# Hadamard evictions of one half moved from ScalarE to VectorE, and repeated semaphore waits kept in the program

### What is the reference?

```python
x = _layernorm(x + attn(x, Wq, Wk, Wv, Wo))          # causal within a segment of 1024
# feed-forward part:
h = fwht(x * SU_ug) / SCALE                          # fwht: normalized Walsh-Hadamard transform
up = h @ W_up.T * (Wscale_ug[:INTER] * SCALE)
gate = h @ W_gate.T * (Wscale_ug[INTER:] * SCALE)
h = fwht(silu(gate) * up * SU_dp) / SCALE
x = _layernorm(x + h @ W_down.T * (Wscale_dp * SCALE))
```

### Which lines change?

The record of what each engine has already waited for is removed, so that every wait that the program asks for is issued, also one whose value the engine has seen before. And the eviction of the 128-point transform for tokens 0 to 511 goes from ScalarE (`copy`) to VectorE (`tensor_copy`), with the waits that belong to it.

```diff
     def __init__(self):
         self.ops = {k: [] for k in self.KEYS}
         self.last = {}
-        self.hi = {k: {} for k in self.KEYS}
-
-    def _wait_h(self, eng, semh, val):
-        key = id(semh)
-        if self.hi[eng].get(key, -1) >= val:
-            return
-        self.hi[eng][key] = val
-        self.ops[eng].append(
-            (lambda e, _s=semh, _v=val: e.wait_ge(_s, _v), None, 0))
 
     def add(self, eng, fn, sem=None, k=1):
         if eng in self.SELF_ORDER and eng in self.last:
             lsem, lval = self.last[eng]
-            self._wait_h(eng, lsem, lval)
+            self.ops[eng].append(
+                (lambda e, _s=lsem, _v=lval: e.wait_ge(_s, _v), None, 0))
...
     def wait(self, eng, sem, val):
         if val is None:
             raise RuntimeError("wait target is None")
-        self._wait_h(eng, sem.h, val)
+        self.ops[eng].append(
+            (lambda e, _s=sem.h, _v=val: e.wait_ge(_s, _v), None, 0))
...
             if t_i >= 2:
-                P.wait("t", s_sc, z1ev0[t_i - 2])
+                P.wait("t", s_ve, z1ev0[t_i - 2])
             z1h0[t_i] = P.add("t", lambda t, _t=t_i: t.matmul(
                 pB[:, (_t % 2) * 512:(_t % 2) * 512 + 512], hadU,
                 xp0[:, _t % 2, :], start=True, stop=True), s_pe)
-            P.wait("s", s_pe, z1h0[t_i])
+            P.wait("v", s_pe, z1h0[t_i])
             jj = t_i // 2
             if jj >= 2 and t_i % 2 == 0:
-                P.wait("s", s_z[jj % 2], z1out0[jj - 2])
-            z1ev0[t_i] = P.add("s", lambda s, _t=t_i: s.copy(
+                P.wait("v", s_z[jj % 2], z1out0[jj - 2])
+            z1ev0[t_i] = P.add("v", lambda v, _t=t_i: v.tensor_copy(
                 out=zb6[:, (_t // 2 % 2) * 2 + (_t % 2), 0:512],
-                in_=pB[:, (_t % 2) * 512:(_t % 2) * 512 + 512]), s_sc)
+                in_=pB[:, (_t % 2) * 512:(_t % 2) * 512 + 512]), s_ve)
             if t_i % 2 == 1:
-                P.wait("y", s_sc, z1ev0[t_i])
+                P.wait("y", s_ve, z1ev0[t_i])
...
             if j == 0:
                 P.wait("t", s_pre, PRE_T)
-                P.wait("t", s_sc, z1ev0[15])
+                P.wait("t", s_ve, z1ev0[15])
```

### What does the profiler show before the change?

The page is one execution under the profiler, slowest core; times in us unless marked ns, Lnnn a source line. Parts: engine busy times, 40 slices in busy tenths (PEclk is TensorE's granted clock), DMA queues, the critical chain, the costliest instruction groups (busy, mean ns, idle before and its releaser), DMA issues.

```text
span 2432.3 us, 23103 instructions; the slowest of 8 cores (2423.7 to 2432.3 us)
## 1 busy us (share of the span) xinstructions
PE 2021.4 (83%) x8816; PEld 839.6 (35%) x8816; DVE 468.5 (19%) x753; ACT 524.8 (22%) x553; POOL 178.0 (7%) x287
## 2 busy tenths in 40 slices
PE   3877768866548739999999999999994799999991
PEld 1322222221112204444444444444441344444440
DVE  0222222222252140111111111111113300000005
ACT  0044444445522221111111111111113200000000
POOL 1000001110000000000000000000000000000004
PEclk9999988976668859999999999999997999999995
DMA  8321122320006424555555555555555444444433
GB/s 124 62 35 30 32 35 44 61 35 0 1 9 113 87 69 70 96 87 96 88 95 96 95 90 93 91 91 91 99 95 198 124 77 72 77 71 77 71 51 138
DMA packets 60090, 186.32 MB, mean 77 GB/s; under 512 B 5552, under 2 KB 13872, under 8 KB 57936
## 3 DMA queue, kind: packets, MB, share of 16 engines
q0 software_dynamic: 37968, 134.51, 35.6%
q1 hardware_dynamic: 21152, 47.19, 5.3%
q10 hardware_dynamic: 864, 3.15, 0.3%
HBM read 289.85 MB, written 29.36 MB: 131 GB/s over the span
## 4 chain that ended last, share of the span: by engine, by line
PE 77%; DVE 9%; ACT 7%; DMA 4%; issue 3%; DVEq 0%; ACTq 0%; POOL 0%; SPq 0%; POOLq 0%
PE pS L1010 18%; PE pA L1121 9%; PE pA L994 9%; PE pB L1121 9%; PE pB L994 9%; PE pA L403 4%; PE pB L575 3%; PE pS L603 2%; PE pA L838 2%; PE pA L480 2%; ACT esb L635 2%; DMA scrA<-zscratch 2%; DMA wring<-wk 1%; ACT esb L640 1%; PE pA L339 1%
## 5 line engine op out<-in xcount | busy, mean ns | idle before, releaser
L1010 PE MATMUL pS<-big,wring 128*128 128x512 bf16 x2048 | 452.5, 379 | 0.0
L1010 PEld LDWEIGHTS pS<-big,wring 128*128 128x128 bf16 x2048 | 200.4, 98 | 241.6
L994 PE MATMUL pA<-big,wring 128*128 128x512 bf16 x1024 | 228.3, 381 | 1.6 <-ACT big L937 1.6
L971 ACT CAST scrA<-pS 128x1024 bf16<-128x1024 f32 x64 | 64.8, 1013 | 760.8 <-PE pS L963 760.8
L994 PE MATMUL pB<-big,wring 128*128 128x512 bf16 x1024 | 226.2, 379 | 0.0
L1121 PE MATMUL pA<-big,wring 128*128 128x512 bf16 x1024 | 224.1, 381 | 2.5 <-ACT big L1089 2.5
L1121 PE MATMUL pB<-big,wring 128*128 128x512 bf16 x1024 | 222.4, 379 | 0.0
L603 PE MATMUL pS<-big,scrA 64*128 64x512 bf16 (+3 forms) x384 | 81.9, 396 | 80.6 <-ACT esb L635 37.3
L994 PEld LDWEIGHTS pA<-big,wring 128*128 128x128 bf16 x1024 | 100.6, 98 | 124.6 <-issue 5.2
L1121 PEld LDWEIGHTS pA<-big,wring 128*128 128x128 bf16 x1024 | 99.9, 98 | 126.3 <-issue 8.2
L994 PEld LDWEIGHTS pB<-big,wring 128*128 128x128 bf16 x1024 | 100.2, 98 | 120.8
(11 more groups left out here) (154 smaller groups left out, 1470.4 us busy)
## 6 DMA issues: line engine op xcount, KB each, us to landing
wring<-wu POOLq DMA_DIRECT2D x64, 512.0 KB, 5.2
wring<-wg POOLq DMA_DIRECT2D x64, 512.0 KB, 5.3
wring<-wd POOLq DMA_DIRECT2D x64, 512.0 KB, 5.2
wring<-wo POOLq DMA_DIRECT2D x32, 512.0 KB, 6.4
zscratch<-scrA SPq DMA_DIRECT2D x32, 512.0 KB, 6.6
wring<-wq POOLq DMA_DIRECT2D x16, 512.0 KB, 6.2
scrA<-zscratch SPq DMA_DIRECT2D x8, 1024.0 KB, 5.6
scrB<-zscratch SPq DMA_DIRECT2D x8, 1024.0 KB, 5.4
```

Source lines behind the costliest of these rows:

```text
L971: zev[m] = P.add("s", lambda s, _ps=psGz, _m=m: s.copy(out=zb6[:, (_m // 2 % 2) * 2 + (_m % 2), :], in_=_ps[:]), s_sc)
L994: i = t.matmul(_ps[:, nh * 512:(nh + 1) * 512], w3[:, k, :], b4[:, k, nh * 512:(nh + 1) * 512], start=(k == 0), stop=(k == 15))
L1010: i = t.matmul(_ps[:, nh * 512:(nh + 1) * 512], w3[:, k, :], b4[:, k, nh * 512:(nh + 1) * 512], start=(k == 0), stop=(k == 15))
```

### How fast was the old version?

| What | Value |
|---|---|
| Times of two runs | 2434.7 and 2640.25 us |
| The profiled execution | 2434.09 us |
| Its span on the slowest core | 2432.3 us |
| TensorE matmul busy | 2021.4 us (83%) |
| ScalarE busy | 524.8 us (22%) |
| VectorE busy | 468.5 us (19%) |
| TensorE in the chain that ended last | 77% |
| 720 to 790 us: TensorE, VectorE, ScalarE busy | 49.18, 22.01, 15.08 us |
| Granted TensorE clock, 720 to 790 us | 0.84 |
| Granted TensorE clock, mean over the span | 0.911 |

### What was predicted before the run?

TensorE was taken to set the pace in the second half of the output projection. 2434 + 12 (eviction moved) + 3 (repeated waits in attention) = 2449 us, range 2439 to 2466.

### Faster or slower?

The kernel now needs 0.64% more time.

The kernel with both parts of the change takes 2455.14 us (median of 11 executions), the kernel before 2435.35 us (median of 10). The ratio is 1.0064, with a 95% interval of 1.0052 to 1.0077: 15.6 us slower (12.7 to 18.8 us, each times 2435.35 us).

A forecast was written before the change was run, and what follows sets the result against it.

The forecast's parts named there:

- That VectorE has no slack when TensorE comes to the transforms: Output projection, second half: VectorE ends both pre-scales at 746.49, TensorE reaches the transforms at 746.44; the second pre-scale would wait.
- 1.5 us in each of eight steps, 12 us: Output projection, second half: the second transform starts near 748.2 instead of 746.8, adding 1.5 us per step, 12 us.
- All on the path: Output projection loop: all 12 us lengthen the kernel; what ScalarE sheds was hidden under the projection and gives nothing back.
- The repeated waits, 3 us, a fifth of two hundred on TensorE in attention: Attention: some two hundred extra waits on TensorE, about 0.07 us each where exposed, perhaps a fifth exposed: 3 us.
- That they are hidden in the feed-forward part: Feed-forward part: the repeated waits hide under matmuls of 3 us and more.
- The rival, a clock that falls in the loop and all waits lying bare, 2502 us: Output projection loop and attention: lower clock 20 us, bare waits 35 us, about 2502 us; chance 0.05 for over 2% slower.

### Why was the prediction right in its total and wrong in three of its terms?

The prediction was 2449 us with a range of 2439 to 2466, against 2434 us before: 15 us more. Measured were 15.6 us more (ratio 1.0064) and a median of 2455.14 us. The total is right by luck, as errors of its terms cancel: one loss was sized too small, one gain was denied, and the other loss was put at half of what it is.

The measured loss has two causes of about equal size. With the eviction moved and no repeated waits the kernel took 7.3 us more (4.4 to 10.2), and with the repeated waits and the eviction left on ScalarE 6.8 us more (4.4 to 9.0). The two make 14.1 us and account for the 15.6 us within the intervals.

The cause of the first loss is the order of work on VectorE in the loop of eight steps of the output projection, each with two 128-point transforms: the eviction of a step's first transform stands ahead of the pre-scale of its second, and TensorE waits for that pre-scale. It costs 13.9 us in the loop, of which 7.3 us are left in the kernel's time. With the eviction on VectorE but both pre-scales ahead of both evictions the kernel took the time of before (ratio 0.9996, 0.9986 to 1.0007), and with the eviction left on ScalarE but the second pre-scale held until the first eviction it was 8.0 us slower, like the move itself with 7.3 us. It is neither the engine nor its slower cast (0.69 against 0.59 us). The second loss lies in the 848 waits on values already seen, at 0.1 us each where an engine stands at one; its term below has the numbers.

Point by point:

- That VectorE has no slack when TensorE comes to the transforms, and that the second pre-scale falls behind the first eviction: right. The measured order and the idle time of TensorE are the forecast ones.
- 1.5 us in each of eight steps, 12 us: somewhat small. A step went from 5.87 to 7.50 us with the eviction alone moved, 1.63 us more. The forecast had the eviction start at the end of the first transform; in fact 0.24 us lay between them (the transform starts at 769.38 and lasts 0.39 us, the cast starts at 770.01), and 0.15 us in place of 0.1 between the second pre-scale and its transform (770.81 and 0.35 us, then 771.31). Rounding up hid a part of this. Over the stretch it was 13.9 us, the last 0.9 us of it in the first projection of the loop at the lower clock (5.94 us against 5.00), and 14.2 us with the repeated waits.
- "All on the path", and that nothing comes back: this is the step that failed. The 13.9 us lost in the loop became 7.3 us in the time. Of the difference 4.2 us are seen: the trip through HBM that follows the loop went from 12.0 to 7.8 us. With steps of 5.9 us a weight load is still under way for 2.2 to 4.4 us after the last store is issued, and the first load back is issued 0.5 to 2.4 us behind the next weight load. With steps of 7.5 us the first figure is 0.6 to 1.9 us, and the load back is issued 0.4 to 0.9 us ahead of the weight load. With the kernel before and two of those weight loads cut short the trip took 7.4 us and the kernel was 4.4 us faster, at an unchanged loop. So contention with the weight loads is worth that much; that the longer steps relieve just this contention is read from the traces of the eight cores, and with the eviction on ScalarE and the second pre-scale held, which makes the steps as long, the same trip took 6.9 us. The 16-point transforms behind the trip give nothing back in the mean of the cores (28.7 us before, 29.2 with the eviction moved). The remaining 2.4 us lie within what attention, ahead of the move, shifts between executions and within the interval of the ratio (4.4 to 10.2 us).
- The repeated waits, 3 us, a fifth of two hundred on TensorE in attention: half of what it is. With them alone the kernel was 6.8 us slower (4.4 to 9.0). The price of one where it is bare was 0.1 us (the hand-over to the first transform went from 0.14 to 0.35 us with two of them), not 0.07; in attention there are 317 more on TensorE, not two hundred, and 188 on VectorE and ScalarE that the sum left out; and 848 are in the whole kernel, 462 of them on TensorE. On TensorE alone they cost 3.6 us (1.2 to 5.8). The two intervals overlap, so how the loss splits between TensorE and the other engines stays open; between the last value projection and the first score matmul both show, with 12.2 us before, 12.5 with TensorE's waits and 12.9 with all.
- That they are hidden in the feed-forward part: right for up and gate, 905.5 us against 905.4 with the waits alone. For the regrouping before the down projection it is not settled: 68.7 us against 66.1, but the cores of one execution differ there by 5 us.
- The rival, a clock that falls in the loop and all waits lying bare, 2502 us: it did not come about. Behind the first step TensorE's projections in the loop kept 3.61 us, and the granted clock on core 5 was 1.00 from 748 to 797 us, with a gap of 1.65 us in each step. Only the first projection of the loop ran in part at the lower clock, as it did before. The gap behind the loop had cost clock too, and it became shorter, from 7.8 to 0.9 us on core 5, where the projection behind it went from 6.13 to 3.62 us; but on the other seven cores that projection still took 5.1 to 6.0 us.

### What carries over to other kernels?

An engine that works through its list in order turns a move of work into a new dependency: before moving an eviction to another engine, look at what stands behind it there, and put what the bottleneck waits for next ahead of it; the same casts on VectorE cost 7.3 us in one order and nothing measurable in the other. A loss within a loop is not yet a loss of the kernel: look at the next transfer that shares its DMA engines with the loop's loads. Waits on values already seen are worth leaving out where an engine stands between a release and its next instruction (0.1 us each); under the long runs of matmuls of up and gate they cost nothing that was seen (905.5 us against 905.4).

### What did the runs show of the hardware that was not expected?

A trip of 256 KB to HBM and 256 KB back took 10.2 us beside weight loads and 5.6 us with two of them cut short (core 0). TensorE waits for this trip, and a shorter wait did not always keep its clock: after 7.8 us of idle time the two matmuls behind it took 1.02 us and the projection 6.13 us (core 5 before); after 1.7 us the two took 0.59 us, but the projection 5.3 us (core 1 after the change); after 0.9 us they took 0.61 and 3.62 us (core 5 after the change). Gaps of 1.65 us in steps of 7.6 us left the granted clock at 1.00. VectorE and ScalarE evict 128 partitions by 512 columns of PSUM in 0.69 and 0.59 us, close enough that the choice between them was not seen in the time.
